# Expert units of a fused attention and expert kernel: selection in halves of two tiles

## The diff under test

Two tiles are selected in a row, each into its own half of the columns of the four banks; the wait for the copies then comes once for two tiles, and for both engines. The one-hot transposes stand next to the token transposes at the head of the unit. The logits and the first pair's scatter stand between the two selections, and the other scatters follow the second. VectorE's order changes with it: the one-hot choice now comes before the copy of the second half, and the additions of the later pairs come after that copy. The small steps of the second reciprocal root are spread three to a unit.

```diff
@@ -276,7 +276,7 @@
 
             first = GPT * tile + 4 * hf
             return copy(XS[:, :, :, first:first + 4].rearrange("p k e (j two) -> p k e j two", two=2),
-                        banks[:, 4 + 2 * hf:6 + 2 * hf, 0:2 * P].rearrange("p j (k two e) -> p k e j two", k=KT, two=2))
+                        banks[:, 4 + 2 * hf:6 + 2 * hf, tile % 2 * 2 * P:tile % 2 * 2 * P + 2 * P].rearrange("p j (k two e) -> p k e j two", k=KT, two=2))
 
         def weight_bank(w):
 
@@ -505,7 +505,7 @@
             def norm_unit(n):
 
                 if n >= NORMS:
-                    pool.wait_ge(sel_ready, (n - NORMS + 1) * UT)
+                    pool.wait_ge(sel_ready, (n - NORMS + 1) * (UT // 2))
                 if n == CHUNKS * UNITS - UNITS // 2:
                     pool.wait_ge(late_root, 1)
                 for t in range(UT):
@@ -764,22 +764,23 @@
             pe.wait_ge(onorm_done, B)
             pe.wait_ge(perm_done, AHEAD)
 
-            def select(n, t):
-                tile = n * UT + t
-                if t == 0:
+            def select(n, h):
+                i = n * (UT // 2) + h
+                if h == 0:
                     pe.wait_ge(perm_saved, n + 1)
-                if t == 0 and n > 0 and n % UNITS == 0:
-                    pe.wait_ge(st_dve, n // UNITS * QUADS)
-                    pe.wait_ge(st_act, n // UNITS * QUADS)
-                for hf in range(2):
-                    if tile > 0:
-                        pe.wait_ge((sel_dve, sel_act)[hf], tile)
-                    for k in range(KT):
-                        for j in (2 * hf, 2 * hf + 1):
-                            r = slice(32 * j, 32 * j + 32)
-                            last = nc.tensor.matmul(bank[4 + j][:, k * P:k * P + P], h2[n % NORMS][r, t, k * P:k * P + P],
-                                                    permR[r, n % 2, t * P:t * P + P], start=True, stop=True)
-                    last.then_inc((sel_low, sel_ready)[hf], 1)
+                if i > 0:
+                    pe.wait_ge(sel_dve, i)
+                    pe.wait_ge(sel_act, i)
+                for t in (2 * h, 2 * h + 1):
+                    for hf in range(2):
+                        for k in range(KT):
+                            for j in (2 * hf, 2 * hf + 1):
+                                r = slice(32 * j, 32 * j + 32)
+                                c = t % 2 * 2 * P + k * P
+                                last = nc.tensor.matmul(bank[4 + j][:, c:c + P], h2[n % NORMS][r, t, k * P:k * P + P],
+                                                        permR[r, n % 2, t * P:t * P + P], start=True, stop=True)
+                        if t % 2 == 1:
+                            last.then_inc((sel_low, sel_ready)[hf], 1)
 
             def expand(c, q):
 
@@ -847,24 +848,23 @@
                 pairs = scatters(u) if c > 0 else ()
                 if ahead:
                     unit_transpose(n + AHEAD)
-                select(n, 0)
+                if u == 0 and c > 0:
+                    pe.wait_ge(st_dve, c * QUADS)
+                    pe.wait_ge(st_act, c * QUADS)
                 if n + 1 < CHUNKS * UNITS:
                     one_hot_transpose(n + 1)
+                select(n, 0)
                 if pairs:
                     scatter(c - 1, pairs[0])
-                select(n, 1)
                 if ahead:
                     logits(n + AHEAD)
-                select(n, 2)
-                if pairs:
-                    scatter(c - 1, pairs[1])
-                select(n, 3)
-                if len(pairs) > 2:
-                    scatter(c - 1, pairs[2])
+                select(n, 1)
+                for s in pairs[1:]:
+                    scatter(c - 1, s)
 
             def experts(c):
-                pe.wait_ge(sel_dve, (c + 1) * CT)
-                pe.wait_ge(sel_act, (c + 1) * CT)
+                pe.wait_ge(sel_dve, (c + 1) * (CT // 2))
+                pe.wait_ge(sel_act, (c + 1) * (CT // 2))
                 if c == 0:
                     pe.wait_ge(ffn_in, 16 * 2)
                 expand(c, 0)
@@ -1019,21 +1019,22 @@
             save_pt(B - 1, 7)
 
 
-            def save_selected(c, u, t):
-                act.wait_ge(sel_ready, c * CT + u * UT + t + 1)
-                copy_selected(nc.scalar.copy, u * UT + t, 1).then_inc(sel_act, 1)
+            def save_selected(c, u, h):
+                i = (c * UNITS + u) * (UT // 2) + h
+                act.wait_ge(sel_ready, i + 1)
+                for t in (2 * h, 2 * h + 1):
+                    last = copy_selected(nc.scalar.copy, u * UT + t, 1)
+                last.then_inc(sel_act, 1)
 
             def unit(c, u):
                 n = c * UNITS + u
                 ahead = n + AHEAD < CHUNKS * UNITS
                 if ahead:
                     save_h2T(n + AHEAD)
-                save_selected(c, u, 0)
                 if n + 1 < CHUNKS * UNITS:
                     save_one_hot(n + 1)
+                save_selected(c, u, 0)
                 save_selected(c, u, 1)
-                save_selected(c, u, 2)
-                save_selected(c, u, 3)
 
             def experts(c):
                 def save_inner(q):
@@ -1355,13 +1356,16 @@
             keep_statistics(B - 1)
             mark(nc.vector.memset(newt[:, :], 0.0))
 
-            def save_selected(c, u, t):
-                dve.wait_ge(sel_low, c * CT + u * UT + t + 1)
-                copy_selected(nc.vector.tensor_copy, u * UT + t, 0).then_inc(sel_dve, 1)
-
-            def late_root_steps(c, u, t):
-                if c == 0 and u * UT + t < ROOT_STEPS:
-                    roots_step(u * UT + t, slice((B - 4) * QT, TILES), late_root)
+            def save_selected(c, u, h):
+                i = (c * UNITS + u) * (UT // 2) + h
+                dve.wait_ge(sel_low, i + 1)
+                for t in (2 * h, 2 * h + 1):
+                    last = copy_selected(nc.vector.tensor_copy, u * UT + t, 0)
+                last.then_inc(sel_dve, 1)
+
+            def late_root_steps(c, u, i):
+                if c == 0 and 3 * u + i < ROOT_STEPS:
+                    roots_step(3 * u + i, slice((B - 4) * QT, TILES), late_root)
 
             def finish(c, s):
                 n = c * (CT // 2) + s
@@ -1379,22 +1383,17 @@
                 late_root_steps(c, u, 0)
                 if pairs:
                     finish(c - 1, pairs[0])
-                save_selected(c, u, 1)
+                if ahead:
+                    tied_logits(n + AHEAD)
                 late_root_steps(c, u, 1)
                 if ahead:
-                    tied_logits(n + AHEAD)
-                save_selected(c, u, 2)
+                    group_maximum()
                 late_root_steps(c, u, 2)
-                if pairs:
-                    finish(c - 1, pairs[1])
-                if ahead:
-                    group_maximum()
-                save_selected(c, u, 3)
-                late_root_steps(c, u, 3)
                 if ahead:
                     one_hot(n + AHEAD)
-                if len(pairs) > 2:
-                    finish(c - 1, pairs[2])
+                save_selected(c, u, 1)
+                for s in pairs[1:]:
+                    finish(c - 1, s)
 
             def experts(c):
                 def save_inner(q):
```

## What the kernel has to compute

```python
def reference(x, adj, Wq, bq, Wk, bk, Wv, bv, Wo, bo, controller, f1, f2):   # x: 32 x 256 x 256, f32
    x = x + gnn(layernorm(x), adj, ...)      # masked attention, 8 heads of 32
    x = x + ffn(layernorm(x), controller, f1, f2)
    return x

def ffn(x, controller, f1, f2):              # 16 experts x 4 sets = 64, F = 32
    grouped = x.reshape(B, S // 16, 16, D)   # groups of 16 tokens
    logits = einsum('bgtd,des->bgtes', grouped, controller) + tie
    perm = (logits == max(logits, axis=-3))  # each expert and set takes one token of each group
    intermediate = einsum('bgtd,desf->bgtesf', grouped, f1)
    inner = relu(einsum('bgtesf,bgtes->bgesf', intermediate, perm))
    inter2 = einsum('bgesf,esfd->bgesd', inner, f2)
    return einsum('bgesd,bgtes->bgtd', inter2, perm).reshape(B, S, D)
```

## Baseline

| | |
|---|---|
| time, median of 3 | 769.68 us (769.06 to 771.16) |
| span of the profiled execution | 768.9 us |
| units of the first chunk, start of the first selection to start of the experts | 514.2 to 540.6 us |
| TensorE busy in 514.2 to 540.6 us | 21.61 us of 26.40 |
| share of the DMA engines in that stretch | 0.01 |
| units of the third chunk after its first scatters (633.0 to 654.8 us), TensorE busy | 18.79 us of 21.80 |
| share of the DMA engines in that stretch | 0.96 |

### One profiled run, no edit

The page is one execution under the profiler, slowest core; times in us unless marked ns, Lnnn a source line. Parts: engine busy times, 40 slices in busy tenths (PEclk is TensorE's granted clock), DMA queues, the critical chain, the costliest instruction groups (busy, mean ns, idle before and its releaser), DMA issues.

```text
span 768.9 us, 22658 instructions
## 1 busy us (share of the span) xinstructions
PE 714.7 (93%) x7206; PEld 554.5 (72%) x7206; DVE 584.6 (76%) x2402; ACT 545.0 (71%) x1622; POOL 181.3 (24%) x375
## 2 busy tenths in 40 slices
PE   7899999999999999999999999868998988987945
PEld 7788888888888888888888888646555555554623
DVE  6789899898898898898988988847656656654612
ACT  4889899989998898999899988835454454452510
POOL 2030230330321312303303213537225225200000
PEclk9999999999999999999999999999999999998969
DMA  6876876786787777867867776840699999999999
GB/s 181 196 172 163 187 189 159 170 193 155 171 192 168 165 185 169 187 164 167 195 148 177 173 163 134 220 139 2 270 325 304 382 314 307 370 316 305 377 355 326
DMA packets 121494, 166.01 MB, mean 216 GB/s; under 512 B 15296, under 2 KB 84416, under 8 KB 121184
## 3 DMA queue, kind: packets, MB, share of 16 engines
q1 hardware_dynamic: 118944, 163.18, 76.7%
q10 hardware_dynamic: 2304, 1.58, 0.8%
q0 software_dynamic: 192, 0.52, 0.2%
HBM read 47.78 MB, written 41.94 MB: 117 GB/s over the span
## 4 chain that ended last, share of the span: by engine, by line
PE 79%; DMA 9%; DVE 4%; SPq 3%; issue 2%; ACT 2%; POOL 0%; DVEq 0%
PE bank L636 14%; PE bank L588 14%; PE bank L623 8%; PE bank L660 8%; PE bank L649 8%; PE bank L610 7%; PE bank L812 6%; DMA stage<-scratch 5%; PE bank L791 5%; PE bank L780 3%; DMA scratch<-stage 2%; PE bank L838 2%; SPq L399 2%; PE bank L581 2%; DMA XRlast<-scratch 1%
## 5 line engine op out<-in xcount | busy, mean ns | idle before, releaser
L956 ACT ACTIVATE Ps<-Ps,nmax 128x256 f32<-128x256 f32 x512 | 254.6, 501 | 19.9 <-DVE nmax L1170 19.7
L1170 DVE CUSTOM_DVE_ANT_0 Ps<-bank,masks 128x256 f32<-128x256 f32 x512 | 192.7, 420 | 27.3 <-issue 27.3
L636 PE MATMUL bank<-ident,Ps 128*128 128x128 f32 x1024 | 134.7, 274 | 2.0 <-ACT Ps L956 1.3
L636 PEld LDWEIGHTS bank<-ident,Ps 128*128 128x128 f32 x1024 | 114.7, 141 | 11.5 <-issue 3.4
L588 PE MATMUL bank<-hT,WT 128*128 128x256 f32 x512 | 121.1, 380 | 0.5 <-ACT hT L913 0.4
L588 PEld LDWEIGHTS bank<-hT,WT 128*128 128x128 f32 x512 | 92.4, 190 | 11.0 <-ACT Vs L929 0.8
L513 POOL TENSOR_SCALAR h<-X,mv,roots 128x256 f32<-128x256 f32 x64 | 79.3, 1252 | 87.8 <-PE bank L780 82.4
L956 ACT ACTIVATION_READ_ACCUMULATOR Ps<-Ps,nmax 128x1 f32 x512 | 97.7, 191 | 0.0
L623 PE MATMUL bank<-stack 128*128 128x256 f32 x512 | 91.4, 311 | 0.8 <-DMA stack<-parts 0.8
L1181 DVE COPY PTs<-bank 128x512 f32<-128x512 f32 x128 | 86.4, 675 | 0.2
L623 PEld LDWEIGHTS bank<-stack 128*128 128x128 f32 x512 | 71.5, 189 | 17.9 <-issue 13.1
(11 more groups left out here) (100 smaller groups left out, 1051.4 us busy)
## 6 DMA issues: line engine op xcount, KB each, us to landing
stack<-parts SPq DMA_DIRECT2D x506, 128.0 KB, 2.5
scratch<-stage SPq DMA_DIRECT2D x64, 512.0 KB, 4.3
stage<-scratch SPq DMA_DIRECT2D x96, 256.0 KB, 4.4
X<-in_x SPq DMA_DIRECT2D x32, 256.0 KB, 2.9
rbc<-turned SPq DMA_DIRECT2D x128, 64.0 KB, 2.1
out<-X SPq DMA_DIRECT2D x32, 256.0 KB, 4.3
XRlast<-scratch SPq DMA_DIRECT2D x16, 512.0 KB, 8.7
f1s<-in_L_ffn_f SPq DMA_DIRECT2D x1, 2048.0 KB, 9.2
```

The lines of the kernel that those rows point to most:

```text
L636: last = nc.tensor.transpose(PTb[h % 2][:, k * N + t * P:k * N + t * P + P], Ps[:, pr % 2, t, h % 2, k * P:k * P + P], ident[:, :])
L956: last = nc.scalar.activation(Ps[:, pr % 2, t, h, :], Ps[:, pr % 2, t, h, :], ACT.Exp, bias=nmax[:, pr % 2, t, h:h + 1], scale=-1.0, accum ...
L1170: last = nc.vector.tensor_tensor_reduce(out=Ps[:, pr % 2, t, h, :], in0=s_bank(n)[:, h * N:h * N + N], in1=masks[:, t, :], scale=1.0, scal ...
```

## Measured

Change in run time: +0.63%.

The changed kernel takes 775.69 us (median of 18 runs), the kernel before 770.63 us beside it: a ratio of 1.0063, 95% interval 1.0046 to 1.0079. It is slower, by about 4.9 us at that ratio. The profiled execution of the changed kernel has a span of 773.7 us.

A forecast was written before the change was run, and what follows sets the result against it. TensorE and the copies were taken to bound the first chunk's units, the last scatter's wait for a gather the later ones. First chunk -1.2 us, later chunks +4.7, sum +3.5: 773.2 us, range 768.8 to 776.8.

The forecast's parts named there:

- scatters that wait or stand late: Third chunk: the third pair's wait for VectorE and the fourth unit's first scatter behind two selections, together charged 2.2 us.
- VectorE's order makes the third pair wait: Second and third chunk: choice, two copies and addition, 2.9 us in a row, before the third pair may enter bank 3.
- The surplus of that wait: Second and third chunk: 2.2 us more than the addition alone, partly hidden by gather latency.
- The fourth unit's first scatter, behind two selections, holds back the last gather: Later chunks: this late scatter adds to the loss; with the wait's surplus, 1.7, 2.2 and 0.8 us are charged.
- The first chunk gains 1.2 us: First chunk: two waits a unit instead of four, 0.4 us a unit off, less the longer wait ahead of the experts.
- The later chunks lose 4.7 us: Second, third and last chunk: charges of 1.7, 2.2 and 0.8 us for late scatters and VectorE's order, +4.7 us.
- The other side: Whole kernel: gathers fill the DMA engines anyway, late scatters cost nothing, the first chunk's gain stays; it ends at 768.5 us.

## Review

### Why the prediction came out right, and where its mechanism missed

The forecast was slower, 773.2 us with a range of 768.8 to 776.8; the change made it 775.69 us against 770.63, a ratio of 1.0063. Its direction was right and its size close, but the size was in good part luck: in the third chunk it charged 2.2 us for scatters that wait or stand late, and the chunk lost 2.73 us by a fall of TensorE's clock that stood in no term of the sum.

**The main cause of the measured outcome is a fall of TensorE's clock behind the new waits.** In the changed kernel TensorE waits 3.08 us ahead of the third pair's scatter, in the second and in the third chunk; the granted clock then falls from 1.0 to about 0.5, and the work behind the wait runs at half speed. The scatter took 1.93 us instead of 1.07 in both chunks, the transposes 1.78 and 1.97 us instead of 1.09, and in the third chunk the one-hot transposes 1.06 instead of 0.66 and the selection 1.74 instead of 1.27: 1.55 and 2.61 us, 4.2 us in sum. From the first chunk's units to the last experts, the stretches at or near half clock add up to 17.5 us, against 7.6 in the kernel before. When TensorE was given unused products to multiply during these waits, with the distance between the scatters still 4.16 us, the time fell to 771.77 us, 1.0005 of the kernel before (0.9984 to 1.0026): about 4.5 us back, from 1.0063 to 1.0005, give or take some 2 us by the two intervals. In the trace of that kernel the third chunk took 57.39 us, as in the kernel before (57.44), and not 60.17: there the clock was the whole loss. The second chunk took 58.68 us at a granted clock of 1.00, no less than the 58.70 of the changed kernel, so that its 1.55 us are read from the slow rows and not shown as saved. The Trainium skill, "TensorE: Matmul & The Clock Gate", Part 1, says that a clock gate runs the engine at 1.2 or 2.4 GHz by how busy it has lately been; the trace agrees, with a granted clock of 1.00 ahead of the wait and 0.51 to 0.52 behind it.

Step by step:

- *VectorE's order makes the third pair wait.* Right, to the rows: one-hot choice 0.85, two copies 1.29, addition 0.69 us one behind the other, and a wait of 3.08 us where the addition alone had stood.
- *The surplus of that wait, 2.2 us less what gathers hide, is what the later chunks lose.* This step failed in the third chunk. With the wait kept and only filled with unused products, that chunk took 57.39 us against 57.44 before: the surplus was hidden there, and what the wait brought with it, the half clock, was missing from the sum altogether. In the second chunk, charged with 1.7 us, the same trace still lost 1.90 us at full clock, some of it to gathers, so that the step is not refuted there. With the addition put ahead of the choice and the copies the wait fell to 0.81 us, and the time stayed at 776.52 us, 1.0060 of the kernel before. In its traced execution, the slowest of six, the scatters waited 29.5 us for gathers, 17.7 in the trace of the changed kernel, and the clock fell in other places.
- *The fourth unit's first scatter, behind two selections, holds back the last gather.* Not so in the second and third chunk of the changed kernel's trace, which end with a wait of 1.74 us for VectorE's addition; in the last chunk the end does wait for that gather, 2.05 us. Moving that scatter ahead of the selection made the kernel slower still, 781.47 us, 1.0120. How much of that loss is the clock (23.7 us of its trace lie in stretches granted 0.53 to 0.59) and how much the order was not separated.
- *The first chunk gains 1.2 us, 0.4 a unit less a longer wait ahead of the experts.* Right for a unit in the middle, 6.59 to 6.18 us, and too small in sum: 2.05 us (26.35 to 24.30). The wait ahead of the experts did grow, from 0.79 to 2.02 us, but the last unit still came out 0.60 us shorter.
- *The later chunks lose 4.7 us.* Too small as well: the rest, to the end, lost 6.71 us in the traces. The two errors partly cancelled.
- *The other side, that gathers fill the DMA engines and the late scatters cost nothing.* It comes near the kernel with filled waits: 1.0005, with the first chunk's gain kept. By that ratio (about 0.4 us more than before, with 2.05 gained) the new order itself still costs some 2.4 us in the later chunks, an estimate from one trace and one ratio; in that trace 1.90 us of it lie in the second chunk.

What stays open: putting only the addition late in the old kernel gave 776.79 us, 1.0059, and filling its waits of 2.25 us gave 1.0029, with intervals that overlap. Its two traced executions took 770.8 and 771.7 us and show no fall of the clock in the later chunks' units; the executions near 777 us were not traced. Their mean granted clocks, 0.979 to 0.984, are no lower than those of the kernel before beside them (0.978 to 0.985, at no more than 772.5 us), though its executions of 770.83 and 772.03 us have 0.987 and 0.985. So nothing on record shows the clock as the cause of that loss, and its cause stays open.

### What to carry to other kernels

A wait of the matrix engine has two prices, its own length and the clock behind it, and here the second was the larger: compare the duration of the same operation ahead of and behind each new wait before pricing the wait itself. Where a change lets an engine wait for a whole row of another's work, fill the wait with unused products of no more than its length to tell the two apart; with 4.73 us of products in a 3.08 us wait (775.59 us, 1.0052) nothing could be told. And when a wait is removed from a stage whose DMA engines are 0.9 busy, look at what ends the next one: here gathers took its place.

### What the runs showed of the hardware that was not expected

- The clock did not fall at every wait. It fell behind waits of 3.08 us, and it did not in the two traced executions of the old kernel with the addition put late, which have two waits of 2.24 to 2.25 us in each of the second and third chunk. In the changed kernel with the addition put ahead of the choice it fell at 600.8 us behind waits of 0.87 us for VectorE and 1.29 us for a gather, close together. The length of a single wait does not decide it alone.
- The Trainium skill, "TensorE: Matmul & The Clock Gate", section "Loop structure matters more than you think", warns of a long DMA wait between products, behind which the engine runs cold, at the lower clock; the runs here show the same for a wait for VectorE, 3.08 us.
- An unused product of 128 x 128 fp32 elements took 0.236 us of TensorE's time in a row of 20 (4.73 us) at full clock.
